# Rotary-key fold in two fp32r passes, key turns between the out-products, output's low part ahead of the key product

### What does this kernel compute?

```python
# b = 64 sequences, lq = 32 queries, lk = 257 keys, H = 16 heads of 128, latent of 128, R = 64
kv_c   = kv @ W_kvc                       # (64, 257, 128)
k_rope = _rope(kv_c @ W_kr, lk)           # (64, 257, 64): [x1 cos - x2 sin, x1 sin + x2 cos]
scores = (einsum(q_nope, k_nope) + einsum(q_rope, k_rope)) * scale
attn   = softmax(where(good, scores, -1e30))
out    = (attn @ v) @ W_o
```

### What does the change do?

- `fold` and `kps` become fp32r. `kps` has two parts: ScalarE writes the high part, a new VectorE operation (`shifted_keys_low`) writes the remainder, and the fold is two matmuls that add up in the same bank. It waits for both parts.
- The product with the table is written back to KR in PSUM; `kp` in SBUF is gone, and ScalarE reads KR.
- On VectorE the output's low part (`out_low`) now stands ahead of `rotary_keys`, and the new operation right behind it.
- On TensorE the four key turns stand between the first and the second head of the slot's first out-product (three matmuls each), ahead of the rotary-key product, with their own waits for `kvt`.

```diff
-    fold = sb("fold", [P, P])
+    fold = sb("fold", [P, P], F32R)
...
-    kp = sb("kp", [P, LM])
-    kps = sb("kps", [P, LM])
+    kps = sb("kps", [P, 2, LM], F32R)
...
# VectorE
                 def rotary_keys(n):
                     dve.wait_ge(kr_done, n + 1)
-                    dve.scalar_tensor_tensor(kp[:], KR[:, 0:LM], KR[:, LM:LK], tk[:, 0:LM], ALU.add, ALU.mult)
+                    dve.scalar_tensor_tensor(KR[:, 0:LM], KR[:, 0:LM], KR[:, LM:LK], tk[:, 0:LM], ALU.add, ALU.mult)
...
+                def shifted_keys_low(n):
+                    dve.wait_ge(kps_s, 2 * n + 1)
+                    dve.scalar_tensor_tensor(kps[:, 1, :], KR[:, 0:LM], kp_last[:, 0:1], kps[:, 0, :].bitcast(F32),
+                                             ALU.add, ALU.subtract).then_inc(kps_s, 1)
...
-                        rotary_keys(n)
                         if three:
                             tile, jb = back_tile(t, j)
                             out_low(n - 3, tile, (s // 4 + (0 if j == 3 else 1)) % 2, jb)
+                        rotary_keys(n)
+                        shifted_keys_low(n)
...
# ScalarE
-                    act.activation(kps[:], kp[:], ACT.Identity, bias=kp_last[:, 0:1]).then_inc(kps_s, 1)
+                    act.activation(kps[:, 0, :], KR[:, 0:LM], ACT.Identity, bias=kp_last[:, 0:1]).then_inc(kps_s, 1)
...
# TensorE
                 def turn_keys(n):
                     after(pe, pt_lo, n - 2)
+                    pe.wait_ge(kvh_s, n + 1)
                     for i in range(2):
+                        if i == 1:
+                            pe.wait_ge(kvt_s, n + 1)
...
                 def fold_keys(n):
-                    pe.wait_ge(kps_s, n + 1)
-                    pe.matmul(KR[:, 0:LM], fold[:], kps[:], start=True, stop=True).then_inc(fold_s, 1)
+                    pe.wait_ge(kps_s, 2 * n + 2)
+                    for a in range(2):
+                        last = pe.matmul(KR[:, 0:LM], fold[:], kps[:, a, :], start=(a == 0), stop=(a == 1))
+                    last.then_inc(fold_s, 1)
...
-                        if j == 3:
-                            if not (isinstance(p, int) and t < 1):
-                                out_product(t - 1, one_tile, FIRST[j], FIRST[j] + 2)
-                        elif not (isinstance(p, int) and t < 2):
-                            out_product(t - 2, two_tiles, FIRST[j], FIRST[j] + 2)
+                        for i in range(2):
+                            if j == 3:
+                                if not (isinstance(p, int) and t < 1):
+                                    out_product(t - 1, one_tile, FIRST[j] + i, FIRST[j] + i + 1)
+                            elif not (isinstance(p, int) and t < 2):
+                                out_product(t - 2, two_tiles, FIRST[j] + i, FIRST[j] + i + 1)
+                            if i == 0:
+                                turn_keys(n)
                         rotary_keys(n)
-                        turn_keys(n)
```

### Where does the old version spend its time?

How to read it: one execution, slowest core, us unless ns; L and a number is a source line. 1 busy time by engine, 2 the same in 40 slices (tenths; PEclk the granted TensorE clock), 3 DMA queues, 4 the chain that set the end, 5 groups by cost and what they waited for, 6 DMA issues and landing times. The chain is left out here.

```text
span 1315.5 us, 25288 instructions
## 1 busy us (share of the span) xinstructions
PE 1250.8 (95%) x8175; PEld 1006.5 (77%) x8194; DVE 935.6 (71%) x2520; ACT 810.6 (62%) x1691; POOL 779.8 (59%) x609
## 2 busy tenths in 40 slices
PE   6999958999999999999999999979999998899998
PEld 5777747899999999999999999767887886444444
DVE  6656646766666666666666666389999998788885
ACT  5633337877777777777777777245545555566665
POOL 5223348878777877877777778134455554344342
PEclk9999989999999999999999999989999999999999
DMA  7527775444444443443444444351211110000000
GB/s 263 201 97 248 232 237 167 139 143 138 134 130 141 142 136 126 147 142 125 142 140 137 130 138 139 104 209 51 72 48 48 48 48 1 9 24 24 21 19 32
DMA packets 109447, 153.76 MB, mean 117 GB/s; under 512 B 8912, under 2 KB 83024, under 8 KB 107344
## 3 DMA queue, kind: packets, MB, share of 16 engines
q1 hardware_dynamic: 109392, 153.05, 36.1%
HBM read 119.46 MB, written 33.55 MB: 116 GB/s over the span
## 5 line engine op out<-in xcount | busy, mean ns | idle before, releaser
L1203 PE MATMUL ps<-wvo,yt 128*128 128x512 f32 x768 | 209.3, 409 | 1.6 <-DVE yt L946 1.6
L878 POOL TENSOR_TENSOR stage<-stage,rinv 128x1024 f32<-128x1024 f32 x64 | 121.3, 1895 | 121.0 <-ACT stage L1054 113.6
L1203 PEld LDWEIGHTS ps<-wvo,yt 128*128 128x128 f32 x768 | 144.2, 188 | 34.5 <-DVE yt L946 2.0
L1046 ACT ACTIVATE stage<-stage,nb 128x257 f32<-128x257 f32 x256 | 127.5, 500 | 54.0 <-DVE nb L960 54.0
L1650 PE MATMUL s_ps<-self_wqkv,s_xnt 128*128 128x512 f32 x576 | 143.8, 404 | 3.1 <-ACT s_xnt L1564 1.8
L861 POOL TENSOR_TENSOR queries_or_context<-cx,queries_or_context 128x1028 fp32r<-128x1028 f32 x63 | 138.1, 2193 | 0.1
L1650 PEld LDWEIGHTS s_ps<-self_wqkv,s_xnt 128*128 128x128 f32 x576 | 107.2, 190 | 30.1 <-ACT self_wqkv L1621 1.8
L1157 PE MATMUL ps<-kvt,qn 128*128 128x256 f32 x768 | 128.4, 289 | 0.9 <-POOL qn L872 0.9
L937 DVE TENSOR_TENSOR pt<-ps,pt 128x512 fp32r<-128x512 f32 x128 | 88.3, 691 | 54.9 <-ACT pt L1073 52.9
L960 DVE CUSTOM_DVE_ANT_0 stage<-ps,stage 128x256 f32<-128x256 f32 x256 | 109.8, 480 | 8.8 <-issue 8.7
L1134 PE MATMUL ps<-queries_or_context,wkvc 128*128 128x258 f32 x768 | 104.3, 286 | 10.6 <-PEq L319 10.6
(11 more groups left out here) (226 smaller groups left out, 3174.0 us busy)
## 6 DMA issues: line engine op xcount, KB each, us to landing
cx<-in_ctxT SPq DMA_DIRECT2D x64, 514.0 KB, 4.2
qn_d<-stage SPq DMA_DIRECT2D x8, 2048.0 KB, 6.4
stage<-qn_d SPq DMA_DIRECT2D x128, 128.0 KB, 2.3
stage<-qr_d SPq DMA_DIRECT2D x128, 128.0 KB, 2.7
stage<-in_Wffn SPq DMA_DIRECT2D x64, 192.0 KB, 2.8
stage<-in_Wffn SPq DMA_DIRECT2D x16, 768.0 KB, 4.7
qr_d<-ln_buf SPq DMA_DIRECT2D x32, 256.0 KB, 4.6
ln_buf<-in_x SPq DMA_DIRECT2D x16, 256.0 KB, 6.0
```

The lines of the kernel that those rows point to most:

```text
L878: pool.tensor_tensor(pr[:, u, :, 0:LM], pr[:, u, :, 0:LM], rinv[:, u, :].rearrange("p (a b) -> p a b", b=1).to_broadcast([P, 4, LM]), ALU. ...
L1046: last = act.activation(pr[:, u, g, :], pr[:, u, g, :], ACT.Exp, bias=nb[:, u, g:g + 1], scale=-1.0, accum_out=rsum[:, u, g:g + 1])
L1203: last = pe.matmul(CB, yt[:, ty, b, k, :], wvo[:, a, head(k), :], start=(k + i == 0), stop=(k == H - 1 and i == 2))
```

### What were the times without the change?

| what | value |
|---|---|
| time, median of 3 runs | 1317.64 us (1316.18 to 1318.53) |
| the profiled execution | 1317.35 us, span 1315.5 us |
| TensorE matmul busy | 1250.8 us (95%) |
| VectorE, ScalarE, GpSimd busy | 935.6, 810.6, 779.8 us |
| key loop, 500 to 600 us: TensorE, VectorE, ScalarE, GpSimd busy | 100.00, 66.02, 74.60, 78.33 us |
| same stretch: granted TensorE clock | 1.00 |
| one slot of the key loop (one L1144 start to the next: 529.07 to 539.14) | 10.07 us |
| ScalarE, 128x256 out of PSUM (L1067) | 0.37 us |
| VectorE, residual, 128x512 (L967, one slot in four) | 0.68 us |
| VectorE, probabilities' low part, 128x512 (L937) | 0.69 us |

### Faster or slower?

Change in run time: +1.7%.

The changed kernel takes 1339.85 us (median of 4 runs, 1339.56 to 1341.4) against 1317.05 us before (median of 4, 1316.18 to 1318.53): a ratio of 1.0174, 95% interval 1.0157 to 1.0192, slower by 22.8 us. The profiled execution spans 1338.2 us, 22.7 more than before.

The account below looks back on a forecast made before the run. TensorE, busy throughout the key loop, was taken as the bound: -0.19 + 0.24 + 0.03 + 0.03 = +0.11 us per slot, 7 us over 64 slots, stated as 6. Predicted 1323.5 us, between 1313 and 1331; slower 0.59.

Parts of the forecast that it names:

- The wait for the remainder: Rotary-key product to fold, each slot: the fold can start at about 2.27 us, TensorE gets there at 2.03, waits about 0.24.
- the handovers: In the chain from rotary-key product to fold: three handovers with the weight load, put at about 0.25 us in all.
- ScalarE's copy: In the chain to the fold, after the last key is ready: ScalarE's copy out of PSUM takes about 0.4 us.
- two-pass fold's gain: TensorE at the fold: fp32 costs about 0.44 us, two fp32r passes 0.25, so 0.19 us less per slot.
- The split out-product: TensorE, the slot's split out-product: it adds a boundary with a wait, about 0.03 us per slot.
- The residual: One slot in four: the residual (0.68 us) follows the remainder, pushes back the low parts, costs perhaps 0.15, or 0.03 per slot.
- Moving the output's low part ahead costs nothing: VectorE, output's low part moved ahead: claimed to cost nothing, as it falls into VectorE's idle time.

### Why was the prediction wrong?

The forecast had the direction right and the size wrong: it gave 1323.5 us (1313 to 1331), and the kernel takes 1339.85. What made it slower is that work of VectorE now lies on paths that TensorE waits for, in three places. The remainder of the shifted keys holds up the fold; behind it the residual holds up the next tile's out-product; and in the first slots the output's low part holds up the product with the table. With the remainder left out, and the same number of matmuls in the same order, the kernel took 1317.82 us, as much as before. Its last 56 steps (a step is the time from one slot to the next) took 556.8 us instead of 576.3, and 563.8 before; its first 7 took 4.2 us more than before, through the third cause and a spell at a lower clock (0.86 from 230 to 240 us).

- **The wait for the remainder was right, its parts only in the sum.** The forecast said that the chain from the rotary-key product to the fold takes 2.27 us where TensorE's own work between them is 2.03, so that it waits 0.24 us. It took 2.19 against 1.94, and TensorE waited 0.25. In the chain, the handovers were put at 0.25 us without a row and took 0.13, and ScalarE's copy was put at 0.4 and took 0.47; that TensorE came 0.09 us earlier as well kept the difference. An ordinary step went from 10.06 to 10.18 us, where the forecast's terms for it, without the residual, make +0.08. Times 42 steps this is 5 of the 22.7 us.
- **Of the two-pass fold's gain half arrived.** It was to save 0.19 us a slot, taken from the spacing of three similar passes. From the fold to the rotary scores the time fell by 0.09 (1.84 to 1.75), and with the new order in both, the slot with two passes and no remainder takes 9.94 us and that with one fp32 matmul 10.03, again 0.09. The saving itself was nearly as large as forecast: between those two kernels the time from the probabilities' turns to the first rotary score fell by 0.17 us (2.70 to 2.53), of it 0.08 ahead of the fold, where the changed kernel waits for the remainder and can't have it. Then 0.07 to 0.08 were lost again between the first two rotary scores (0.19 us instead of 0.11 or 0.12); in the early slots that spacing goes with a printed wait for VectorE's low part of the rotary keys (1.02 us at 210.75), and here no wait is printed, so this cause is likely and not shown. The latent scores behind the key product took 0.07 less (0.79 to 0.72) and made up most of the missing gain by chance. The split out-product cost the expected 0.03: it and the turns and the key product take 2.10 us instead of 2.07.
- **The residual was the step that failed in the long loop.** The forecast let the residual, which one slot in four adds to its output tile, push back the low parts, for 0.15 us in one slot of four. It missed that the out-product behind the fold is in just this slot the first of a new tile, and waits for the residual to have read the bank. Those slots took 10.62 us, 0.44 above the others. With the residual moved ahead of the remainder they took 10.20, and the last 56 steps 5.7 us less. In the sum this term was 2.4 us (16 slots) and measured 6 (14 slots).
- **"Moving the output's low part ahead costs nothing" was read from full slots alone.** There VectorE idles 1.4 us ahead of the table product. In the first slots no out-product gives it that time: the output's low part waits for ScalarE, and the table product waits behind it. Steps 3 to 6 grew from about 8.5 to 9.53 us; with the low part moved back there, they took 8.68. The first 7 steps cost 6.1 us, of which this is 3.4.
- **The first slots have less to cover the remainder with, and this was in no term.** Step 2 has no such low part and no turns of probabilities, and grew by 1.8 us, from 8.26 to 10.08. It took 9.82 to 10.08 in all five kernels with the remainder, and 8.06 to 8.27 in the three without it (before, with the remainder left out, and with the old fold in the new order). Beside the last of these, the wait for the fold's input is 0.5 us longer, the fold gives back 0.2, and 1.5 us are the same work of TensorE, which runs at a lower clock right behind these waits: the granted clock was 0.59 from 211 to 213.3 us and 1.00 at the same place with the old fold.
- **About 4 us lie outside the slots**, 2.0 ahead of the first and 2.0 behind the last. 1.1 of the first stand in code that is the same and were not explained; 1.55 of the second are a group of matmuls that ran at a lower granted clock. In the profiles of the six variants slot 0 came at 192.9 to 194.6 us (here 195.7) and the end 493.6 to 495.7 us after the last slot's `kp_last` (here 495.5, before 493.5); the spread is nearly of the same size, so these 4 us carry no verdict on the change.
- **The range** (18 us wide) rested on the ordinary slot alone. Nearly all of the error lies elsewhere: in the slots with a residual, in the first slots, and in the 4 us outside the loop.

With the residual ahead of the remainder, the turns behind the key product and the first slots' low part behind the table product, and the two-pass fold with its remainder kept, the kernel took 1320.14 us, a ratio of 1.001 (0.9999 to 1.002) to before: so placed, the two-pass fold costs nothing that can be measured, and gains nothing either. Its last 56 steps took 1.1 us less than before, its first 7 2.3 us more, of which 1.6 are step 2. In most slots the probabilities' turns took 0.94 us to the fold, instead of 0.87 before and 0.79 with the remainder left out, so TensorE still waited up to 0.15 us for the remainder, about what the fold saves.

### What carries over to other kernels?

Before an operation is put in a queue, list every operation behind it up to the next idle time, and for each one who waits for it, also who waits to overwrite what it reads; here the residual, pushed back by the new operation, cost 0.44 us in each slot that has it, more than the wait for the new operation itself in any full slot. Read one slot of every kind, the loop's first slots and its once-in-four slot too, and not the typical one times their number. Work moved ahead of a dependent chain shortens the chain only if it was in it, and takes away the cover if it was beside it (here the turns ahead took 0.21 us off the chain and 0.39 off the cover): compare the chain with the covering engine's own work between the same two points.

### What did the runs show of the hardware?

- An fp32 matmul of 256 columns costs TensorE about 0.42 us (521.33 to 523.15 in the trace of before, less 1.40 for the six out-matmuls), an fp32r one of 256 to 258 columns 0.12 us. The Trainium skill, "FP8 and Floating Point Precision", TensorE Precision Notes, puts true fp32 at four passes through the array; 0.42 against 0.12 agrees, roughly. Two fp32r passes as a group of their own took 0.31 to 0.35 us to the next group, not 0.25. And the group ahead of the fold, the eight turns, took 0.79 us to two fp32r passes that did not wait, but 0.87 to one fp32 matmul.
- VectorE writing its product into the PSUM bank that it reads took 0.50 us, into SBUF 0.49. ScalarE reading 128x256 from PSUM with a bias took 0.47 us (written as fp32r), from SBUF 0.51 (written as fp32).
- The granted clock fell behind the longer waits of step 2. In the five kernels with the remainder TensorE waited 0.78 to 0.96 us ahead of the second slot's fold and 1.01 or 1.02 us ahead of its rotary scores; from 210 to 212 us the granted clock was then 0.50 to 0.52 in the four variants, and 0.59 from 211 to 213.3 in the changed kernel. In the three kernels without it the first wait was 0.30 to 0.47 us and the second the same, and the clock stayed at 1.00.
- The clock also fell in the early slots of some executions and not of others. With the residual moved, in 230 to 250 us:

```profile
230.00:240.00 10.00, 8.25 (x50) 7.52 (x50) 6.36 (x23) 6.62 (x18) 7.07 (x7) 0.84 0.40 126
240.00:250.00 10.00, 8.35 (x52) 7.57 (x50) 6.23 (x23) 6.61 (x18) 7.54 (x6) 0.84 0.40 125
```

  The columns are the window, its length, the busy time of TensorE, its weight loads, VectorE, ScalarE and GpSimd, then the granted clock, the DMA share and GB/s. The changed kernel in the same stretch:

```profile
230.00:240.00 10.00, 7.69 (x56) 6.99 (x57) 7.46 (x26) 7.80 (x20) 7.90 (x6) 1.00 0.44 140
240.00:250.00 10.00, 8.03 (x60) 7.30 (x61) 7.52 (x26) 7.80 (x20) 8.12 (x7) 1.00 0.42 127
```

  VectorE and TensorE do the same there in both kernels, since the residual comes later; the steps took 10.81 to 10.83 us at 0.84, and 9.53 at 1.00. At 0.84 part of the window ran at 1.2 GHz and the rest at 2.4. In both kernels TensorE had about 2 us of idle time in each 10 here, so that share alone does not tell them apart, and what does stays open. The Trainium skill, "TensorE: Matmul & The Clock Gate", What's actually happening, says that the default state is the throttled one and that activity releases it. Step 2 above agrees with that; the two executions here leave it open. From 260 to 840 us, where TensorE has no gaps of that kind, every window of 20 us showed 1.00 in all eight profiles.
